# Weighted sums in one PSUM bank in two stages; maxima over pairs of PSUM banks

**Trace summary.** The page is one execution under the profiler, slowest core; times in us unless marked ns, Lnnn a source line. Parts: engine busy times, 40 slices in busy tenths (PEclk is TensorE's granted clock), DMA queues, the critical chain, the costliest instruction groups (busy, mean ns, idle before and its releaser), DMA issues.

```text
span 1584.4 us, 32935 instructions
## 1 busy us (share of the span) xinstructions
PE 1386.9 (88%) x12410; PEld 817.1 (52%) x12474; DVE 1217.2 (77%) x2383; ACT 926.8 (58%) x2039; POOL 787.6 (50%) x1004
## 2 busy tenths in 40 slices
PE   6995789989898989898998989898989898998753
PEld 4884445545455545454555545454555455544321
DVE  6773987878888888878797978788888888786332
ACT  3452156656665666666675657566656666565730
POOL 4543323364546564645455464645464646443533
PEclk8998999999999999999999999999999999999985
DMA  6203442323232322222232323232323222230000
GB/s 245 93 1 45 51 55 37 41 36 46 36 46 36 46 31 36 30 35 34 37 46 37 46 37 46 37 46 36 46 36 43 30 36 31 34 39 7 2 5 5
DMA packets 59638, 65.83 MB, mean 42 GB/s; under 512 B 20312, under 2 KB 58200, under 8 KB 58456
## 3 DMA queue, kind: packets, MB, share of 16 engines
q1 hardware_dynamic: 59048, 62.59, 26.8%
q10 hardware_dynamic: 432, 1.13, 0.2%
HBM read 13.31 MB, written 2.90 MB: 10 GB/s over the span
## 4 chain that ended last, share of the span: by engine, by line
PE 56%; DVE 22%; issue 10%; ACT 7%; POOL 4%; DMA 0%; SPq 0%; POOLq 0%; ACTq 0%; DVEq 0%
PE PS L1207 13%; PE PS L1169 10%; DVE NM L855 9%; PE PS L1184 9%; PE PS L1219 4%; ACT PT L672 4%; PE PS L1237 2%; PE PS L1187 2%; DVE NP L855 2%; POOL S L605 2%; DVE OT L869 2%; PE PS L1314 2%; PE PS L1298 1%; PE PS L1319 1%; PE PS L1332 1%
## 5 line engine op out<-in xcount | busy, mean ns | idle before, releaser
L672 ACT ACTIVATE PT<-PS 128x392 f32<-128x392 f32 (+3 forms) x1408 | 683.9, 522 | 288.1 <-PE PS L1169 280.3
L855 DVE TENSOR_REDUCE NM<-PS 128x1 f32<-128x452 f32 (+4 forms) x1216 | 684.9, 587 | 165.4 <-PE PS L1187 84.4
L1184 PE MATMUL PS<-KA,QA 125*128 125x452 bf16 (+5 forms) x2048 | 486.2, 289 | 39.6 <-DVE NM L855 14.1
L1169 PE MATMUL PS<-QA,KA 128*128 128x392 bf16 (+3 forms) x1344 | 459.3, 344 | 48.7 <-ACT PT L672 44.9
L514 POOL TENSOR_SCALAR_AFFINE_SELECT PT<-PT 128x512 f32<-128x512 f32 (+1 forms) x384 | 250.6, 662 | 278.8 <-ACT PT L672 273.1
L1207 PE MATMUL PS<-PT,VA 128*32 128x196 f32 (+4 forms) x5120 | 310.8, 365 | 34.2 <-POOL PT L514 34.2
L1169 PEld LDWEIGHTS PS<-QA,KA 128*128 128x128 bf16 (+1 forms) x1408 | 143.3, 103 | 231.7 <-ACT PT L672 148.6
L1184 PEld LDWEIGHTS PS<-KA,QA 125*128 125x128 bf16 (+1 forms) x2048 | 186.9, 100 | 144.7 <-DVE NM L855 51.6
L1207 PEld LDWEIGHTS PS<-PT,VA 128*32 128x32 f32 x5120 | 134.2, 109 | 191.6 <-issue 117.3
L1187 PE MATMUL PS<-MASKB,IDB 128*128 128x128 bf16 (+3 forms) x896 | 225.4, 252 | 0.0
L855 DVE TENSOR_REDUCE NP<-PS 128x2 f32<-128x392 f32 (+1 forms) x192 | 112.8, 601 | 34.5 <-PE PS L1187 34.4
(11 more groups left out here) (196 smaller groups left out, 1581.1 us busy)
## 6 DMA issues: line engine op xcount, KB each, us to landing
QA<-Q SPq DMA_DIRECT2D x192, 177.0 KB, 6.4
X<-in_x SPq DMA_DIRECT2D x8, 1176.0 KB, 7.0
KA<-K SPq DMA_DIRECT2D x128, 44.2 KB, 6.8
KA<-K2B SPq DMA_DIRECT2D x64, 44.2 KB, 7.0
MT<-MK SPq DMA_DIRECT2D x64, 44.2 KB, 4.3
out<-OUT SPq DMA_DIRECT2D x16, 160.0 KB
H<-in_txt SPq DMA_DIRECT2D x8, 256.0 KB, 7.3
QA<-NT SPq DMA_DIRECT2D x32, 33.2 KB
```

Source lines behind the costliest of these rows:

```text
L672: act.activation(PT[j][0:r, e0:e0 + ne, lo - j * P:lo - j * P + w], PS[0:r, ring_bank(S_BANKS, p, slot), 0:ne * w].rearrange("p (e w) -> p ...
L855: dve.tensor_reduce(dst, PS[0:r, ring_bank(M_BANKS, 1 - p, slot), 0:ne * w].rearrange("p (e w) -> p e w", e=ne), AX.X, ALU.max, negate=Tru ...
L1169: pe.matmul(PS[0:r, ring_bank(S_BANKS, p, slot), 0:ne * w], KA[p][:, n, j * P:j * P + r], QA[p][:, h0:h0 + ne, lo:lo + w], start=True, sto ...
L1184: mm = pe.matmul(bank[:, e * w:(e + 1) * w], QA[q][0:P - MROWS, n * EXPERTS + e0 + e, s0:s0 + r], KA[q][0:P - MROWS, n, lo:lo + w], start= ...
```

**Timings so far.**

| what | value |
|---|---|
| time, median of 3 executions | 1588.16 us (1587.59 to 1589.25) |
| profiled execution, its time and its span | 1586.36 us, 1584.4 us |
| TensorE matmuls busy | 1386.9 us (88%), 12410 matmuls |
| VectorE busy | 1217.2 us (77%), 2383 instructions |
| ScalarE busy | 926.8 us (58%), 2039 instructions |
| GpSimd busy | 787.6 us (50%), 1004 instructions |
| chain of waits that ended last | TensorE 56%, VectorE 22%, issue 10%, ScalarE 7%, GpSimd 4% |

**Task.**

```python
sx = jnp.einsum('bsh,ndh->bnsd', x, hl_w) + hl_b[None, :, None, :]
pad = sx == 0
q = jnp.einsum('bnsd,neod->bneso', sx, wq)
k = jnp.einsum('bnsd,nod->bnso', sx, wk)
v = jnp.einsum('bnsd,nod->bnso', sx, wv)
causal = jnp.where(jnp.tril(jnp.ones((s, s), bool)), 0.0, -jnp.inf)
scores = jnp.einsum('bnesd,bntd->bnest', q, k) * d ** 0.5 + causal
att = jax.nn.softmax(scores, axis=-1)
qkv = jnp.einsum('bnest,bntd->bnesd', att, v)
qkv = jnp.where(pad[:, :, None], 0.0, qkv)
# gate over the experts, mixture, residual, layer norm -> fx
pm = fx == 0
hx = jnp.where(pm, 0.0, fx @ fc1_w.T + fc1_b)
hx = jax.nn.relu(hx)
hx = jnp.where(pm, 0.0, hx @ fc2_w.T + fc2_b)
hx = layernorm(hx + fx, fnorm_g, fnorm_b)
```

**Modification.** The weighted sums of a head use one PSUM bank (6) in two stages: first the queries up to 511 (tiles 0 to 3, at slots 10, 19 and 22 of a head), then, once VectorE has read them, the queries from 512 on (slots 26 and 27). The masked product is split accordingly. The maxima get four banks as two pairs; where two neighbouring units have the same query tile and key range, they fill a pair and VectorE takes their maxima in one instruction, so that a head has 12 such instructions for its 22 units. The rectifier after the first layer moves to ScalarE, the mask of zero inputs is computed in the VectorE instruction behind it, and GpSimd's FMT tile goes. The slots of many side pieces move by a few.

```diff
@@ -140,17 +140,28 @@
 assert UNITS == len(UNITS_M) == 22
 SLOTS = HEADS * UNITS
 
-PV_AT = (10, 18, 25, 27)
-PIECES = ((PV_AT[0], 0, 0, BANK),
-          (PV_AT[0], 0, BANK, SEQ),
-          (PV_AT[1], 1, P, BANK),
-          (PV_AT[1], 1, BANK, SEQ),
-          (PV_AT[2], 2, 256, BANK),
-          (PV_AT[2], 2, BANK, SEQ),
-          (PV_AT[2], 3, 3 * P, BANK),
-          (PV_AT[2], 3, BANK, SEQ),
-          (PV_AT[3], 4, BANK, SEQ),
-          (PV_AT[3], 5, 5 * P, SEQ))
+
+MAX_OPS = []
+for _u, _x in enumerate(UNITS_M):
+    if MAX_OPS and len(MAX_OPS[-1]) == 1 and UNITS_M[MAX_OPS[-1][0]][:3] == _x[:3]:
+        MAX_OPS[-1].append(_u)
+    else:
+        MAX_OPS.append([_u])
+OPS = HEADS * len(MAX_OPS)
+MAX_PLACE = {_u: (_k, _n, _n == len(_op) - 1) for _k, _op in enumerate(MAX_OPS) for _n, _u in enumerate(_op)}
+
+LOW_AT, HIGH_AT = (10, 19, 22), (26, 27)
+LOW_TILES = BANK // P
+PIECES = ((LOW_AT[0], 0, 0, BANK),
+          (LOW_AT[1], 1, P, BANK),
+          (LOW_AT[2], 2, 2 * P, BANK),
+          (LOW_AT[2], 3, 3 * P, BANK),
+          (HIGH_AT[0], 0, BANK, SEQ),
+          (HIGH_AT[0], 1, BANK, SEQ),
+          (HIGH_AT[0], 2, BANK, SEQ),
+          (HIGH_AT[0], 3, BANK, SEQ),
+          (HIGH_AT[1], 4, BANK, SEQ),
+          (HIGH_AT[1], 5, 5 * P, SEQ))
 LAST_UNIT = [max(u for u, x in enumerate(UNITS_S) if x[0] == j) for j in range(TILES)]
 
 Q_PARTS, K_PARTS = (1, 1, 2, 2, 1, 3), (1, 2, 1, 2, 3, 1)
@@ -158,7 +169,7 @@
 KDIM = PARTS * D
 MROWS = 3
 
-MASK_LAG, OT_AT, SEL_AT = 1, 27, 35
+MASK_LAG, OT_AT, SEL_AT = 1, (23, 27), 35
 
 
 
@@ -268,7 +279,6 @@
         FO = sb("FO", [P, TILES, HEADS, D])
         OUT = sb("OUT", [P, TILES, E])
         FXT = sb("FXT", [P, PADDED])
-        FMT = sb("FMT", [E, PADDED], BF16)
         HXT = sb("HXT", [P, PADDED])
         S4 = sb("S4", [P, 6, HEADS * TILES, EXPERTS])
 
@@ -353,7 +363,7 @@
 
             return ((0, width // 2), (width // 2, width))
 
-        S_BANKS, M_BANKS, PV_BANK, MISC = (0, 1), (2, 3, 4), 5, 7
+        S_BANKS, M_PAIRS, PV_BANK, MISC = (0, 1), (2, 4), 6, 7
 
         def ring_bank(banks, p, slot):
 
@@ -372,16 +382,17 @@
             return isinstance(it, int) and it == 1
 
         PROJ_HALF = (2, 0, 1)
-        OUT_LAG, NORM_LAG = 0, 9
-        A_AT = (1, 3, 4, 6, 8, 9)
-
-        PROJ_AT = (22, 31, 38, 42, 65, 73)
-        V_AT, TURN_AT, RESID_AT = (3, 7), (17, 19), 20
-        DEN_AT, MIX_AT, Y_AT = 16, 31, 35
-        FX_AT, FC1_AT, FC2_AT, Z_AT = (49, 50), (52, 54), 60, 62
-        FO_AT, FG_AT = (76, 77), 82
-        MAX0_AT, MAX1_AT = 62, 9
-        SPLIT0_AT, SPLIT1_AT = 50, 6
+        OUT_LAG, NORM_LAG = 0, 7
+        A_AT = (2, 4, 5, 7, 9, 10)
+        RELU_LAG, REST_LAG, CAST_LAG = 0, 2, 4
+
+        PROJ_AT = (21, 32, 40, 47, 69, 74)
+        V_AT, TURN_AT, RESID_AT = (7, 11), (16, 18), 19
+        DEN_AT, MIX_AT, Y_AT = 16, 32, 38
+        FX_AT, FC1_AT, FC2_AT, Z_AT = (49, 50), (52, 55), 61, 66
+        FO_AT, FG_AT = (77, 82), 84
+        MAX0_AT, MAX1_AT = 65, 9
+        SPLIT0_AT, SPLIT1_AT = 48, 1
         CLEARS, WIDE_CLEARS, FIRST_CLEARS = 15, 2, 6
 
         def known_first_heads(b):
@@ -555,7 +566,7 @@
                             clear(CLEARS - 5, CLEARS)
 
                         for idx, at in enumerate(PROJ_AT):
-                            if slot == at + OUT_LAG + 3:
+                            if slot == at + CAST_LAG:
                                 half, c = PROJ_HALF[idx // 2], idx % 2
                                 lo, hi = halves(SEQ)[c]
                                 if half < 2:
@@ -587,14 +598,6 @@
                                                    RAW[:, n, :, 0:RAWC].rearrange("p t (e c) -> p t e c", e=EXPERTS)[:, :, :, 0:D],
                                                    W4[:, k6, :].rearrange("p k (e o) -> p k e o", o=1).broadcast_to((P, TILES, EXPERTS, D)),
                                                    ALU.mult).then_inc(S("mixed"), 1)
-                        for c, at in enumerate(FX_AT):
-                            if slot == at + 1:
-                                lo, hi = halves(PADDED)[c]
-                                pool.wait_ge(S("fxt"), 2 * b + c + 1)
-                                at_least(pool, "hxt", 2 * (b - 1) + c + 1)
-                                apart(pool)
-                                pool.tensor_scalar(FMT[:, lo:hi], FXT[0:E, lo:hi], 0.0, 0.0, ALU.is_equal, ALU.is_equal).then_inc(S("fxt_mask"), 1)
-                                pool.wait_ge(S("fxt_mask"), 2 * b + c + 1)
                         for name, at, v in (("y", Y_AT + 4, 6), ("z", Z_AT + 4, 12)):
                             if slot == at:
                                 done(pool, f"{name}_var", b + 1)
@@ -667,8 +670,11 @@
                     r = rows(j)
                     act.wait_ge(S("scores"), count + 1)
 
-                    if UNITS_S[u - 1][0] != j or u == 0:
-                        at_least(act, "summed", (it * HEADS + n - 1) * TILES + j + 1)
+                    if u == 0 or UNITS_S[u - 1][0:2] != (j, lo):
+                        if lo < BANK:
+                            at_least(act, "low_summed", (it * HEADS + n - 1) * LOW_TILES + j + 1)
+                        else:
+                            at_least(act, "summed", (it * HEADS + n - 1) * TILES + j + 1)
                     act.activation(PT[j][0:r, e0:e0 + ne, lo - j * P:lo - j * P + w],
                                    PS[0:r, ring_bank(S_BANKS, p, slot), 0:ne * w].rearrange("p (e w) -> p e w", e=ne),
                                    ACT.Exp).then_inc(S("exped"), 1)
@@ -755,6 +761,12 @@
                                 lo, hi = halves(PADDED)[c]
                                 act.wait_ge(S("fxt_psum"), 2 * b + c + 1)
                                 act.copy(FXT[0:E, lo:hi], PS[0:E, 7, 0:hi - lo]).then_inc(S("fxt"), 1)
+                        for c, at in enumerate(FC1_AT):
+                            if slot == at + RELU_LAG:
+                                lo, hi = halves(PADDED)[c]
+                                act.wait_ge(S("fc1_psum"), 2 * b + c + 1)
+                                at_least(act, "fc2_psum", b)
+                                act.activation(HXT[0:E, lo:hi], PS[0:E, MISC, 0:hi - lo], ACT.Relu).then_inc(S("fc1_relu"), 1)
                         for c, at in enumerate(FO_AT):
                             if slot == at + OUT_LAG:
                                 lo, hi = halves(PADDED)[c]
@@ -845,29 +857,43 @@
                 def maximum(b, slot):
 
                     n, u = divmod(slot, UNITS)
-                    i, lo, w, e0, ne = UNITS_M[u]
+                    k, place, last = MAX_PLACE[u]
+                    if not last:
+                        return
+                    i, lo, w, e0, ne = UNITS_M[u - place]
                     r = query_tile(i)[1]
-                    heads = slice(n * EXPERTS + e0, n * EXPERTS + e0 + ne)
+                    op, banks = n * len(MAX_OPS) + k, place + 1
+                    heads = slice(n * EXPERTS + e0, n * EXPERTS + e0 + banks * ne)
                     dst = NM[0:r, i, heads] if lo == 0 else NP[0:r, i - (TILES - 2), heads]
-                    dve.wait_ge(S("max_scores"), b * SLOTS + slot + 1)
-                    if slot % (SLOTS // 2) == 0:
-                        at_least(dve, "max_rest", 2 * (b - 1) + slot // (SLOTS // 2) + 1)
-                    dve.tensor_reduce(dst, PS[0:r, ring_bank(M_BANKS, 1 - p, slot), 0:ne * w].rearrange("p (e w) -> p e w", e=ne), AX.X, ALU.max,
-                                      negate=True).then_inc(S("maxed"), 1)
+                    at = M_PAIRS[op % 2]
+                    dve.wait_ge(S("max_scores"), b * OPS + op + 1)
+                    if op % (OPS // 2) == 0:
+                        at_least(dve, "max_rest", 2 * (b - 1) + op // (OPS // 2) + 1)
+                    if ne == 1:
+                        src = PS[0:r, at:at + banks, 0:w]
+                    elif banks == 1:
+                        src = PS[0:r, at, 0:ne * w].rearrange("p (e w) -> p e w", e=ne)
+                    else:
+                        src = PS[0:r, at:at + banks, 0:ne * w].rearrange("p a (e w) -> p a e w", e=ne)
+                        dst = dst.rearrange("p (a e) -> p a e", e=ne)
+                    dve.tensor_reduce(dst, src, AX.X, ALU.max, negate=True).then_inc(S("maxed"), 1)
 
                 def whole_maxima(b, half):
 
                     h8 = slice(half * 8, half * 8 + 8)
-                    dve.wait_ge(S("maxed"), b * SLOTS + (half + 1) * SLOTS // 2)
+                    dve.wait_ge(S("maxed"), b * OPS + (half + 1) * OPS // 2)
                     stage(dve.tensor_tensor(NM[:, TILES - 2:TILES, h8], NM[:, TILES - 2:TILES, h8], NP[:, :, h8], ALU.min), "max_whole")
 
-                def sums(b, n, q):
-
-                    dve.wait_ge(S("summed"), (b * HEADS + n + 1) * TILES)
-                    dve.wait_ge(S("pads_in"), 16 * EXPERTS * (b + 1))
-                    at_least(dve, "raw_psum", b * HEADS + n)
```

(74 more changed lines are left out.)

**Forecast.** TensorE was taken to set the end; of its waits of 57 us in 1000, some 90 us over the kernel with other small idle spans, about a quarter, 22 us, would come back: 1566 us, range 1540 to 1592.

**After the run.** Faster: a run takes 1.6% less time than it did.

| | before | after |
|---|---|---|
| time, median of 4 executions | 1588.69 us (1587.59 to 1589.25) | 1562.62 us (1560.85 to 1564.70) |
| ratio of after to before | | 0.9837, 95% interval 0.982 to 0.9854 |
| span of the profiled execution | 1584.4 us | 1558.7 us |
| TensorE matmuls busy | 1386.9 us | 1390.8 us |
| TensorE not busy (span less busy) | 197.5 us | 167.9 us |

The kernel became 26 us faster. Both traces hold the same 12410 matmul records, and TensorE's busy time did not fall. So the whole difference of the spans (25.7 us) is 29.6 us less idle time of TensorE against 3.9 us more busy time.

What follows compares the result with a forecast made beforehand.

Steps and rivals of the forecast that it cites:

- main step: VectorE's maxima: two banks read in one instruction, 12 instead of 22 a head, about 98 us less, net nearly 90 us.
- TensorE sets the end: TensorE, 240 to 1440 us: busy 1107.11 of 1200 us, matmuls unchanged, so only its 93 us of idle time can shrink.
- about a quarter of it comes back: TensorE's waits: 57 us in 1000, some 90 us with other small idle spans over the kernel, a quarter back, 22 us.
- VectorE loses nearly 90 us: VectorE, 64 heads: 640 fewer maximum instructions, about 98 us less, with about 10 us given back by the split masked product.
- a fixed part of 154 ns: VectorE's maxima: 680 ns over 512 elements, 487 over 324, estimated as 1.03 ns an element and 154 ns fixed.
- The split of the masked product: VectorE: the product of 896 ns, 64 times, split in two, giving back about 10 us of the saving.
- The lighter VectorE makes the gain: VectorE running late delays ScalarE's squares or copies, then exponentials, for which TensorE waits 28.6 us in 1000; indirect gain.
- GpSimd loses 48 us of pad masks: GpSimd: the pad mask of 1503 ns, 32 times, goes, 48 us less.
- TensorE's wait for diagonal masks shrinks: TensorE waits 27.9 us in 1000 for GpSimd's diagonal masks, part of the 57 us expected to come back by a quarter.
- The way to the slower side: Low sums of tile 384, issued three slots earlier: half a microsecond more a head, 32 us, 1605 us; chance of slower 0.19.

**Why the prediction came true in its time and not in its main step.**

Main cause. The gain of 26 us (1588.7 to 1562.6 us, ratio 0.9837) is less idle time of TensorE, 197.5 to 167.9 us, with the same matmuls. It comes from three parts that, of what was tried, gained only together: VectorE does the side work of a pair's first slot ahead of both maxima of the pair, which makes some of its results for ScalarE and GpSimd earlier (the variance of one norm of each sample by 1.0 us) and its maxima later; a fourth PSUM bank lets TensorE go on while the maxima are late; and the side work stands at slots that fit this. The kernels that show it differ in one thing each. With all three parts and 22 single maximum instructions a head the kernel took 1562.4 us; the same without the order 1608.1 us, and without the fourth bank 1597.3 us. With all three and the two-bank instructions, but the side work at its old slots, it took 1667.1 us. In the kernel before, the order alone made 1604.1 us, the moved slots with the rectifier on ScalarE 1607.9 us, both of these 1604.0 us. The new use of PSUM alone, at the old slots and in the old order, was not tried. Of the 46 us between 1608.1 and 1562.4, some 24 us are TensorE's clock by an estimate from its average of 0.98 over 1200 us in the slower kernel, where it fell for a short time in most samples.

Point by point:

- "TensorE sets the end, only its 93 us of idle time between 240 and 1440 us can shrink, and about a quarter of it comes back." Right. Matmul busy time went from 1386.9 to 1390.8 us, and the idle time in that stretch from 92.9 to 65.0 us, 30% less. The forecast was 22 us, the measured gain 26.
- "VectorE loses nearly 90 us." Wrong, and this is the step that failed. VectorE's busy time fell by 15 us, 1217.2 to 1202.2. The prediction took a fixed part of 154 ns for each maximum instruction from the durations at 512 and 324 elements; but an instruction with work behind it overlaps its successor by 80 ns. With the two-bank instructions split up again in the changed kernel, 640 more instructions added 32.6 us, 51 ns each: 33 us where the prediction had 98. (The kernel with 22 single instructions and banks handed back one by one is busy 22.6 us more than the changed one, 35 ns each.) The split of the masked product costs 9.4 us of busy time (57.3 us before, 43.8 and 22.9 after), near the 10 forecast. And two steps of the norms got longer, 635 to 949 ns and 573 to 818 ns, 18 us for 64 instructions, which the prediction did not have. These sum to 5 us less; a product of another norm that got shorter (929 to 547 ns, 16 times) gives 6 more, and the last 4 of the 15 are not assigned.
- "The lighter VectorE makes the gain, through ScalarE's squares and copies." The path was right, its driver wrong. ScalarE's wait for centred values fell from 24.4 to 5.3 us in 1000, TensorE's for exponentials from 28.6 to 2.6. But a kernel in which VectorE is busy 1224.8 us, more than before, is as fast (1562.4 us). What counts is when VectorE does the side work, not how much it does. Fewer instructions are worth 10 us where banks are handed over by pairs (1572.7 us with them split up). The kernel that has single instructions and hands each bank over as soon as it is read loses nothing against the changed one.
- "GpSimd loses 48 us of pad masks, and TensorE's wait for diagonal masks shrinks." The wait shrank, from 27.9 to 12.1 us in 1000, but not for that reason. With the pad mask back on GpSimd the wait stayed at 12.9 us. That kernel took 1583.5 us: bank 7 then stays taken until VectorE has read it, and the product behind waits 14.8 us in 1000 for it, about 20 us over the kernel.
- "The way to the slower side is half a microsecond more for each head at the low sums right behind their mask, 32 us, of which the lighter VectorE returns few: 1605 us." It did not happen: the wait for masks fell. The sum is also off: 1588 and 32 are 1620 us, and 1605 would need 15 us back, nearly half. The real danger lay in parts of the change without the others. Of nine kernels with one or more parts of the change left out, six were slower than the kernel before (1597.3 to 1667.1 us). In three of these the granted clock fell to 1.2 GHz for a short time in most samples, 0.98 on average from 240 to 1440 us, which is some 24 us of that stretch; in two others the average was 0.99.

The time was thus right partly by balance: a saving on VectorE three times too large, and a gain by order and the fourth bank that was not seen.

How much each of the three parts is worth can't be said by itself, as each depends on the others. Which of the moved slots matter was not tried. The first of the two longer norm steps goes with GpSimd's diagonal mask: in both traces it takes 0.55 or 0.56 us in each of its instances with no mask beside it and 0.68 to 0.98 us in each with one. No run moved the mask away, and the second step is not as clean (0.78 us with no mask beside it), so why they grew is open.

**What to carry to other kernels.**

When every engine works through a fixed list, look first at the order on the engine that serves several others: bulk work that has a spare buffer goes behind the small results that others wait for, and the order, the buffer and the places of the side work are moved together. A part tried alone says little: here the order alone lost 15 us and the moved slots alone 19, and with the fourth bank they gained 26. And price a merged instruction by the distance of starts when the engine has a backlog, not by an instruction's duration.

**What was not expected of the hardware.**

- VectorE starts its next instruction while the last still shows as running: start to start 0.54 us for a duration of 0.62, 1.02 us for 1.10.
- TensorE's granted clock fell behind a single pause of 1.73 us. With four single banks in slot order, 2.57 us busy of 4.30 were followed by a stretch at 0.72 on average. With the maxima two by two the same place of the sample reads as follows, and the clock stays at 1.00:

```profile
655.00:659.00 4.00, 2.86 (x52) 1.38 (x48) 3.47 (x6) 1.43 (x4) 3.79 (x6) 1.00 0.00 0
659.00:663.00 4.00, 3.71 (x27) 2.24 (x31) 3.58 (x9) 2.92 (x8) 3.02 (x6) 1.00 0.01 4
```

- The same VectorE product of 384 elements takes between 557 and 979 ns after the change. A long one stands beside a diagonal mask of GpSimd (0.63 us, from 658.21 us on):

```profile
658.27 0.97 DVE L913 TENSOR_TENSOR YC<-YC,S 128x384 f32<-128x384 f32 x1 [2.35 <-POOL S L608]
```

  All 30 instances beside a mask take 0.97 or 0.98 us, the two with no GpSimd work beside them 0.56. Before the change the instances beside a mask take 0.68 to 0.98 us and the others 0.55 or 0.56, though most of these stand beside other GpSimd work. That the mask slows the product is likely from this; no run takes the two apart.
